# GpSimd scales four of a block's eight slabs instead of three, in the first pass of a graph network

## The diff under test

The constant that says how many of a block's eight slabs GpSimd scales goes from three to four. ScalarE's loop then runs over four slabs, and its relu over GpSimd's slabs is 128x384 where it was 128x288.

```diff
-    X_RING, Y_RING, HOTS, QUADS, ATTRS, ROWS_P = 10, 10, 6, 12, 5, 3
+    X_RING, Y_RING, HOTS, QUADS, ATTRS, ROWS_P = 10, 10, 6, 12, 5, 4
```

## What the kernel has to compute

```
def _layernorm(x, axis=-1, eps=1e-05):
    m = jnp.mean(x, axis=axis, keepdims=True)
    v = jnp.var(x, axis=axis, keepdims=True)
    return (x - m) / jnp.sqrt(v + eps)
...
# x (100000, 96) f32, 50000 edges sorted by dst
h = jnp.maximum(_layernorm(x, axis=-1), 0.0)
x = x + _L0_gnn_ref(h, edge_index, ...)    # two layers: h @ W, gather by src, times norm, segment sum, tanh, layernorm
h = jnp.maximum(_layernorm(x, axis=-1), 0.0)
x = x + _L1_gnn_ref(h, edge_index, edge_attr_96, ...)   # gather, add attr, relu, segment sum, two products
...
deg = jax.ops.segment_sum(jnp.ones(src.shape, x.dtype), dst, num_segments=n)
dis = jax.lax.rsqrt(deg)
norm = dis[src] * dis[dst]
```

## Baseline

| what | value |
|---|---|
| time, median of 3 runs | 2577.3 us (2570.1 to 2578.88) |
| the profiled execution's own time | 2570.65 us |
| its span | 2568.8 us |
| busy share of PE, DVE, ACT, POOL | 80%, 79%, 80%, 63% |
| ScalarE's slab instructions of the first pass, first and last start | 63.0 and 289.7 us |
| ScalarE instructions from 180 to 300 us, six to a block | 312 |
| ScalarE's wait in the pass for a store to land | 13.4 us |

### Profiler output for the unedited kernel

The page is one execution under the profiler, slowest core; times in us unless marked ns, Lnnn a source line. Parts: engine busy times, 40 slices in busy tenths (PEclk is TensorE's granted clock), DMA queues, the critical chain, the costliest instruction groups (busy, mean ns, idle before and its releaser), DMA issues.

```text
span 2568.8 us, 51515 instructions
## 1 busy us (share of the span) xinstructions
PE 2061.2 (80%) x15372; PEld 1854.1 (72%) x15372; DVE 2040.4 (79%) x5738; ACT 2047.5 (80%) x5786; POOL 1620.7 (63%) x2754
## 2 busy tenths in 40 slices
PE   5000299989999986888888899971999999999988
PEld 4000299889899976787787788871788888878877
DVE  8858378778788683999999999897777788777665
ACT  4979668878888594888887887584999989887855
POOL 4755677777777726777767556502777757756440
PEclk9999989999999797999988988795999999998979
DMA  3789668879888675466665655443565655545533
GB/s 132 257 305 402 224 230 289 287 266 311 271 284 281 196 245 189 138 207 200 194 193 180 200 186 183 141 163 114 161 176 176 181 172 172 176 150 152 151 112 104
DMA packets 262429, 523.35 MB, mean 204 GB/s; under 512 B 101244, under 2 KB 102544, under 8 KB 262148
## 3 DMA queue, kind: packets, MB, share of 16 engines
q1 hardware_dynamic: 218468, 451.39, 51.0%
q0 software_dynamic: 43680, 68.58, 11.5%
HBM read 324.98 MB, written 194.81 MB: 202 GB/s over the span
## 4 chain that ended last, share of the span: by engine, by line
PE 46%; DVE 26%; ACT 11%; POOL 7%; issue 5%; DMA 3%; SPq 1%; DVEq 0%; ACTq 0%
PE ps L1342 22%; POOL got_f_ L758 7%; DVE hot_ L996 7%; PE ps L1377 7%; PE ps L1387 6%; PE ps L1326 6%; ACT rows_f_ L1149 6%; PE ps L1358 6%; DVE stat_b_ L828 4%; DVE stat_a_ L828 4%; DVE rows_f_ L1072 3%; DVE y_f_ L1063 2%; DMA got_f_<-table,src_of 2%; DVE low_f_ L968 2%; ACT got_f_ L1233 1%
## 5 line engine op out<-in xcount | busy, mean ns | idle before, releaser
L758 POOL DMA_INDIRECT got_f_<-table,src_of x1365 | 1453.1, 1065 | 744.5 <-issue 373.6
L1342 PE MATMUL ps<-hot_,high_f_ 128*96 128x304 f32 (+46 forms) x3750 | 1002.9, 303 | 153.4 <-DVE hot_ L996 151.3
L1342 PE MATMUL ps<-hot_,low_f_ 128*96 128x304 f32 (+46 forms) x3750 | 974.5, 298 | 0.0
L1342 PEld LDWEIGHTS ps<-hot_,high_f_ 128*96 128x96 f32 (+1 forms) x3750 | 673.3, 180 | 223.0 <-DVE low_f_ L968 112.0
L996 DVE TENSOR_SCALAR hot_<-node_at,dst_of 128x240 fp32r<-128x240 f32 (+36 forms) x1644 | 753.6, 495 | 74.5 <-PE ps L1342 73.0
L1342 PEld LDWEIGHTS ps<-hot_,low_f_ 128*96 128x96 f32 (+1 forms) x3750 | 674.8, 180 | 28.9
L1179 ACT ACTIVATE y_f_<-ps,ds 128x96 f32<-128x96 f32 x1568 | 388.5, 376 | 80.9 <-PE ps L1358 80.6
L1167 ACT COPY z_f_<-ps 97x1024 f32<-97x1024 f32 (+2 forms) x294 | 302.2, 1028 | 159.2 <-PE ps L1342 158.4
L828 DVE BATCH_NORM_STATS2 stat_a_<-y_f_ 128x6 f32<-128x192 f32 x976 | 304.5, 350 | 5.1 <-ACT y_f_ L1179 4.2
L1326 PE MATMUL ps<-ident_f,in_f_ 128*97 128x128 f32 (+1 forms) x1568 | 220.8, 287 | 108.2 <-DMA in_f_<-table 108.2
L1200 ACT ACTIVATE y_f_<-y_f_,shift_a_,rstd_a_ 128x96 f32<-128x96 f32 x784 | 293.6, 509 | 0.0
(11 more groups left out here) (120 smaller groups left out, 2434.6 us busy)
## 6 DMA issues: line engine op xcount, KB each, us to landing
x_f_<-in_x SPq DMA_DIRECT2D x146, 384.0 KB, 6.0
table<-rows_f_ SPq DMA_DIRECT2D x98, 396.0 KB
in_f_<-table SPq DMA_DIRECT2D x98, 396.0 KB
table<-rows_f_ SPq DMA_DIRECT2D x98, 392.0 KB
in_f_<-table SPq DMA_DIRECT2D x98, 392.0 KB
table<-rows_f_ SPq DMA_DIRECT2D x98, 388.0 KB
in_f_<-table SPq DMA_DIRECT2D x98, 388.0 KB
skip<-x_f_ SPq DMA_DIRECT2D x97, 384.0 KB, 4.4
```

Source lines behind the costliest of these rows:

```text
L758: pool.indirect_dma_start(out=got_f[g][:, u * w:(u + 1) * w], out_offset=None, in_=table[:, :], in_offset=bass.IndirectOffsetOnAxis(ap=src ...
L1342: last = pe.matmul(acc[0:w, h, :].rearrange("m (s p) -> m s p", p=P)[:, :, p0:p0 + pw], part[:, u * wide_w:u * wide_w + w], hot_view(slot, ...
```

## Measured

New time over old: 0.9956, so close to no change.

After the change the kernel takes 2561.61 us in the median (2559.5 to 2564.72, 6 runs), beside 2573.36 us before in the same measurement: the ratio is 0.9956 (0.994 to 0.9971), so it is faster by 11.75 us. The profiled execution took 2564.72 us, with a span of 2562.9 us; it is the slowest of the six.

A forecast was written before the change was run, and what follows sets the result against it. The prediction took transfers to bound the middle of the first pass and ScalarE its later part. There 52 blocks x 0.28 us gave 14.6 us, cut to 12 for transfers: 2577 - 12 = 2565 us, between 2555 and 2576.

The forecast's parts named there:

- a block of ScalarE would go from 2.12 to 1.84 us: First pass, where ScalarE is full: one slab fewer saves 0.36 us, the wider relu takes some back, gain 0.28 us a block.
- the 0.14 us that were allowed: ScalarE's relu in the first pass: a third wider, it costs at most 0.14 us more, likely half of that.
- GpSimd's block would take 1.94 us: First pass: GpSimd's block grows from 1.54 us to about 1.94 us between memsets, and ScalarE waits little for it.
- the middle of the pass: Stretch where ScalarE is busy 15.2 of 20 us: transfers at 284 GB/s were said to bound it, so nothing is won.
- the later part: First pass from 180 us on, ScalarE full: some 52 blocks left, each 0.28 us shorter, 14.6 us in all.
- transfers would take some of it back: Late first pass: at 402 GB/s a block's load and store take 1.94 us, so the gain was taken as 12 us.
- the three layers behind the pass: Layers after the first pass: they start 12 us earlier and stay as they are.
- the two causes behind the 12: First pass: transfers hold ScalarE back in the middle; later ScalarE itself is full, and its shorter block gives the gain.

## Looking back

### Why the prediction was right in its sum, and wrong in one of its causes

The main cause of the 11.75 us: ScalarE's block in the first pass became 0.28 us shorter, and that counts only late in the pass. Up to about 172 us, while SyncE issued the stores of the first 37 blocks of 98, SyncE set the pace of the stores; behind that ScalarE did, with transfers taking back a part. The first gather, which waits for all stores of the pass, starts at 284.3 us instead of 293.1, 8.8 us earlier. With ScalarE's part of the change alone (GpSimd left at three slabs, the fourth unscaled) it started at 283.5 us and the kernel took 0.9968 (0.9954 to 0.9983) of the time before; with GpSimd's part alone it started at 294.0 us, and nothing was gained.

- That a block of ScalarE would go from 2.12 to 1.84 us was right: 1.84 us was measured. The relu grew by 0.08 us, within the 0.14 us that were allowed.
- That GpSimd's block would take 1.94 us beside the memsets that it also does, and hold nobody up was right: 1.94 us, and ScalarE waited for it about 3 us in the whole pass.
- That the middle of the pass would win nothing was right, but the cause was wrong, and this is the step that failed: "the transfers, at 284 GB/s beside the small index loads, hold it back". With the loads cut to a quarter from the 21st block on, and three slabs, the DMA engines' share fell to 0.52, ScalarE was still busy for only 15.7 of 20 us from 140 to 160 us, and the first gather moved from 293.1 to 291.8 us. What held it was SyncE's own work: it issues two small loads of edge indices, a block's store and a later block's load in turn, 1.7 us, and then reads the start of the next index load from a tile, 1.29 us more. A block cost it 2.99 us with these small loads and 3.00 us in the kernel before, more than ScalarE's 2.12. So stores were issued late, and ScalarE's waits named the stores. With the starts as constants of the program and nothing else changed, ScalarE was busy for all 20 of 20 us there with three slabs, and the first gather started at 279.1 us with three slabs and 260.8 us with four. The wrong cause did no harm to the sum, as with either cause the middle wins nothing. The Trainium skill's page "Perfetto Trace Analysis", section "Optimizing DMA Performance", counts the issuing engine's sequencer as a bound of its own beside the DMA engines, and gives a solid track of DMA slices as its mark. The trace agrees that the bound lay with the issuing engine, with the DMA engines' share at 0.52; the mark wasn't there, as 1.29 of a block's 2.99 us held no DMA issue. The Trainium skill's page "DMA: Bandwidth & Descriptors", section "Latency and other measured facts", gives about 600 ns as the floor of a `tensor_load`; here such a read took 459 to 900 ns, 770 in the median, so its lowest was under that.
- That the later part would win 52 x 0.28 = 14.6 us if nothing else held it was borne out: with the loads cut to a quarter, the step from three to four slabs moved the first gather by 14.3 us (one profile of each). That transfers would take some of it back was right in kind and too small in size: I took off 2.6 us, to 12; with full loads the first gather moved by 8.8 us, so transfers took 5.5 us. From 180 to 260 us the DMA engines moved 401 to 405 GB/s without a break before the change as well as after it, so the faster ScalarE met transfers that went no faster: from 180 us on it waited 5.4 us for stores in seven waits instead of 2.1 us in one, and not at all with the loads cut to a quarter.
- That the three layers behind the pass would start earlier and otherwise stay holds as far as it can be read: from the first gather to the end the profiles of the kernels before and after and of the six variants have between 2273.2 and 2284.6 us. That scatter is wider than the 3 us between the 8.8 us of the pass and the 11.75 us of the median, so these 3 us aren't explained, and need no cause: the interval of the ratio goes from 7.5 to 15.4 us.

The forecast of 12 us thus met the measured 11.75 us partly by luck: the pass gave 8.8 in the profiles, and one of the two causes behind the 12 was wrong.

What stays open: with GpSimd's extra slab alone, written to tiles of its own, the kernel took 1.0024 (1.0004 to 1.0044) of the time before, about 7 us more, while its pass ended only 0.9 us later. These were eight more small tiles, which nothing read; whether their place matters wasn't tried. In the whole change GpSimd's slab shows no such cost: the ratio there is 0.9956, and 0.9968 with ScalarE's part alone.

### What to carry to other kernels

When an engine waits for a store to land, look at the queue that issued it before blaming the bytes: list the issues of two blocks with their gaps, and compare the period with the compute engine's; a transfer rate below the highest that the same trace shows, here 284 GB/s beside 402, is a hint. Count each resource in the stretch where it could bind: here SyncE's 2.99 us, ScalarE's 2.12 us and the transfers' 1.94 us (an estimate, 0.78 MB at 402 GB/s) a block lay close together, so 0.28 us taken from one was worth 8.8 us of a possible 27 (98 x 0.28).

### What the runs showed of the hardware that I had not expected

Reading one start from a tile into a register took SyncE 770 ns in the median, and with what surrounds it 1.29 us between two issues, more than three of its DMA issues of 0.32 to 0.42 us. In the middle of the pass the issue of a load cost SyncE 0.42 us whether it moved 384 KB or 96 KB. Over the whole pass issues of 384 KB took 0.47 and 0.52 us in the median for the two rings of input tiles and 2.2 us at the longest (one of 2.15 us began at 203.68 us, in a stretch of 403 GB/s), and with the loads cut to 96 KB from the 21st on 0.43 us and 0.96 us.
